# A decoder kernel of one core: the experts' rows joined inside the Taylor stage, and two weight banks instead of eight

### What is the reference?

```python
x = _layernorm(x + _L0_attn_ref(x, ...))        # three gated branches: compressed, selected, windowed
x = _layernorm(x + _L0_xattn_ref(x, ctx, ...))
x = _layernorm(x + _L0_ffn_ref(x, Wr, W1, W2))  # 8 experts with a capacity
x = _layernorm(x + _L1_attn_ref(x, ...))        # Taylor attention, 16 heads
x = _layernorm(x + _L1_xattn_ref(x, ...))
x = _layernorm(x + _L1_ffn_ref(x, ...))         # causal attention, then the banked MLP

# _L0_ffn_ref
comb = jnp.where(kept[:, None], eout[flat], t)
factor = jnp.where(kept, pmax, jnp.ones_like(pmax))
out = (comb * factor[:, None]).reshape(B, S, D)

# _L1_ffn_ref: BANK = 8, TOPK = 2; fc maps 128 to 512 features, pj 512 to 128
def bank_linear(x, s1, s2, mixw, logits):
    vals, idxs = jax.lax.top_k(logits, TOPK)
    coeffs = jax.nn.softmax(vals).astype(x.dtype)
    def member(w1, w2, wm, shift):
        h = blockdiag(x, w1, n_in)
        h3 = jnp.roll(h.reshape(-1, n_in, BLK), shift, axis=1)
        h = jnp.swapaxes(h3, 1, 2).reshape(sh + (in_f,)) @ wm.T
        return blockdiag(h, w2, n_out)
    outs = jax.vmap(member)(s1[idxs], s2[idxs], mixw[idxs], idxs % n_in)
    return jnp.einsum('k,k...->...', coeffs, outs)
```

### What does the change do?

- `combine` is gone. The gathers of the experts' rows, four batches to a semaphore, go to GpSimd's program of the Taylor stage. VectorE mixes, takes statistics and norms two batches ahead of the one that TensorE works on, and writes `xs` itself. The first eight and the last two batches of these two programs are written out, the others loop.
- The two chosen banks of each of the two matrices are found at the start of the cross stage and fetched by an indirect transfer from one table for each matrix, in which each bank lies already turned by its shift and block-diagonal. They are folded at the start of the feed-forward stage.
- In the first attention stage the order of work on TensorE and ScalarE is another.

```diff
@@ -139,6 +139,16 @@
         body(b, False, 2)
     body(n - 2, False, 1)
     body(n - 1, False, 0)
+def over_batch_peeled(eng, n, front, end, body):
+    for b in range(front):
+        body(b, b)
+    with eng.Fori(front, n - end) as b:
+        body(b, front)
+    for b in range(n - end, n):
+        body(b, b)
@@ -461,20 +471,20 @@
                 turn_shifted(b)
                 mask_turned()
                 importance(b)
+                if not last:
+                    turn_x(b + 1)
                 score_turned(b)
                 if not last:
-                    turn_x(b + 1)
+                    project(b + 1)
                 pick(b)
-                if not last:
-                    project(b + 1)
+                mix(b)
                 if not first:
                     turn_small(b - 1)
-                mix(b)
-                if not first:
-                    turn_o(b - 1)
                 if not last:
                     turn_q(b + 1)
                     turn_k(b + 1)
+                if not first:
+                    turn_o(b - 1)
                 score_small(b)
                 if not first:
@@ -543,21 +553,20 @@
             def body(b, first, last):
                 q2_out(b)
-                exps(b, 0)
                 if not last:
                     xT_out(b + 1)
+                exps(b, 0)
                 exps(b, 1)
+                oT_out(b)
                 if not first:
                     smallT_out(b - 1)
-                oT_out(b)
                 if not last:
                     new_values(b + 1)
                     gate_exp(b + 1)
+                    qT_out(b + 1)
+                    kT_out(b + 1)
                 if not first:
                     o_out(b - 1)
-                if not last:
-                    qT_out(b + 1)
-                    kT_out(b + 1)
                 small_exp(b)
             over_batch(act, NB, body)
...
@@ -816,6 +827,12 @@
             take_ctx(0)
             residual(0)
             take_x(1)
+            pool.wait_ge(s.bank_at, 1)
+            for n, table in enumerate((G.dram["f2_fc"], G.dram["f2_pj"])):
+                for t in range(TOPK):
+                    pool.indirect_dma_start(G.banks[:, n, t, :], None, table,
+                                            bass.IndirectOffsetOnAxis(ap=bank_at[:, n, t:t + 1], axis=0)).then_inc(G.banks_in, 16)
             def stage_rows(b, at, turn):
                 j = at % 4
@@ -1017,6 +1034,8 @@
                 act.wait_ge(inverted[u], b)
                 act.copy(den[:, PAIR * u:PAIR * (u + 1), :], den_ps[:, sums(u)].rearrange("p (n t) -> p n t", n=PAIR)).then_inc(den_out[u], 1)
+            act.wait_ge(s.two_in, 1)
+            act.activation(two[:], two[:], ACT.Exp).then_inc(s.two_out, 1)
             xT_out(0)
             q_out(0)
             k_out(0)
@@ -1092,6 +1111,22 @@
                 dve.wait_ge(s.rT_ps, b)
                 dve.tensor_scalar(xr[:], r[:], mv[:, 0:1], rstd[:], ALU.subtract, ALU.mult).then_inc(s.xr_ready, 1)
                 dve.tensor_scalar(G.x[:, b, :], r[:], mv[:, 0:1], rstd[:], ALU.subtract, ALU.mult).then_inc(s.x_out, 1)
+            own = Own(dve, s.own_bank, 8, 0)
+            dve.wait_ge(G.loaded["f2"], 16 * G.n_dma["f2"])
+            for n in range(2):
+                logits = G.f2_logits[:, n * BANK:(n + 1) * BANK]
+                own(dve.max(best[:, n], logits))
+                own(dve.max_index(best_at[:, n], best[:, n], logits))
+            dve.tensor_tensor(two[:], best[:, :, 0:2], spread(best[:, :, 0], 2, 2), ALU.subtract).then_inc(s.two_in, 1)
+            own(dve.tensor_copy(chosen[:], best_at[:, :, 0:2]))
+            own(dve.tensor_scalar(chosen[:], chosen[:], float(P), G.c_row[:], ALU.mult, ALU.add))
+            dve.tensor_copy(bank_at[:], chosen[:]).then_inc(s.bank_at, 1)
+            dve.wait_ge(s.two_out, 1)
+            own(dve.tensor_reduce(both[:], two[:], AX.X, ALU.add))
+            own(dve.reciprocal(both[:], both[:]))
+            dve.tensor_tensor(G.bank_part[:], two[:], spread(both[:], 2, 2), ALU.mult)
+            own.end()
             clip(0, 0)
             clip(0, 1)
...
-def combine(nc, G, results, gather_at, own_part, expert_part):
...
-            for b in range(NB):
-                if b >= RING:
-                    pool.wait_ge(s.mixed, 2 * (b - RING + 1))
-                pool.indirect_dma_start(back[:, b % RING, :], None, results,
-                                        bass.IndirectOffsetOnAxis(ap=gather_at[:, b:b + 1], axis=0)).then_inc(gathered[b % RING], 16)
-            pool.wait_ge(s.mean_ready, NB)
-            pool.tensor_scalar(rstd[:], mv[:, :, 1], LN_EPS, None, ALU.add).then_inc(s.eps, 1)
-            pool.wait_ge(s.eps, 1)
-            pool.tensor_tensor(rstd[:], rstd[:], G.c_mhalf[:].broadcast_to([P, NB]), ALU.pow).then_inc(s.rstd_ready, 1)
...
-            inner_products(0, 0)
-            for k in range(BANK):
-                inner_products(k, 1)
-                fold(k, 0)
-                if k + 1 < BANK:
-                    inner_products(k + 1, 0)
-                fold(k, 1)
...
-            def take_back(b):
-                dve.tensor_scalar(G.x[:, b, :], G.x[:, b, :], own_part[:, b:b + 1], None, ALU.mult).then_inc(s.mixed, 1)
-                dve.wait_ge(gathered[b % RING], 16 * (b // RING + 1))
-                dve.wait_ge(s.mixed, 2 * b + 1)
-                dve.scalar_tensor_tensor(G.x[:, b, :], back[:, b % RING, :], expert_part[:, b:b + 1], G.x[:, b, :],
-                                         ALU.mult, ALU.add).then_inc(s.mixed, 1)
-                dve.wait_ge(s.mixed, 2 * b + 2)
-                dve.bn_stats(stats[:, b, :], G.x[:, b, :]).then_inc(s.stats_ready, 1)
-            for k in range(BANK):
-                for n in range(2):
-                    dve.wait_ge(inner_done[n], k + 1)
-                    dve.wait_ge(used[n], k)
-                    dve.tensor_scalar(inner[n][:], inner_ps[n][:], weight[:, n, k:k + 1], None, ALU.mult).then_inc(inner_ready[n], 1)
-                    for b in range((2 * k + n) * NB // (2 * BANK), (2 * k + n + 1) * NB // (2 * BANK)):
-                        take_back(b)
-            for b in range(NB):
-                dve.wait_ge(s.stats_ready, b + 1)
-                dve.bn_aggr(mv[:, b, :], stats[:, b, :]).then_inc(s.mean_ready, 1)
-            for n, dst in enumerate((G.fc, G.pj)):
-                dve.wait_ge(used[n], BANK)
-                dve.tensor_copy(dst[:], sum_ps[n][:]).then_inc(s.folded, 1)
-            dve.wait_ge(s.folded, 2)
-            dve.wait_ge(s.rstd_ready, 1)
-            with dve.Fori(0, NB) as b:
-                dve.tensor_scalar(G.x[:, b, :], G.x[:, b, :], mv[:, b, 0:1], rstd[:, bass.ds(b, 1)], ALU.subtract,
-                                  ALU.mult).then_inc(s.x_out, 1)
-            dve.wait_ge(s.x_out, NB)
-def layer1_taylor(nc, G):
...
@@ -1503,9 +1372,18 @@
         @block.gpsimd
         def _(pool):
-            def take(b):
-                pool.wait_ge(s.xT_ps, b)
-                pool.tensor_copy(xs[:], G.x[:, b, :]).then_inc(s.xs_ready, 1)
+            def gather(t):
+                for b in range(4 * t, 4 * t + 4):
+                    pool.indirect_dma_start(back[:, b, :], None, results,
+                                            bass.IndirectOffsetOnAxis(ap=gather_at[:, b:b + 1], axis=0)).then_inc(gathered[t], 16)
+            def join_rsqrt(b):
+                own = Own(pool, s.join_var, 1, b)
+                pool.wait_ge(s.join_stats, b + 1)
+                own(pool.tensor_tensor(join_rstd[:], join_mv[:, 1:2], G.c_ln_eps[:], ALU.add))
+                pool.tensor_tensor(join_rstd[:], join_rstd[:], G.c_mhalf[:], ALU.pow).then_inc(s.join_rstd, 1)
+                own.end()
             def rsqrt_var(b):
                 own = Own(pool, s.own_var, 1, b)
@@ -1514,15 +1392,20 @@
                 pool.tensor_tensor(rstd[:], rstd[:], G.c_mhalf[:], ALU.pow).then_inc(s.rstd_ready, 1)
                 own.end()
-            take(0)
-            def body(b, first, last):
-                if not last:
-                    take(b + 1)
-                if not first:
+            gather(0)
+            join_rsqrt(0)
+            gather(1)
+            join_rsqrt(1)
+            def body(b, at):
+                if at + 2 < NB // 4:
+                    gather(at + 2)
+                if at >= 1:
                     rsqrt_var(b - 1)
-            over_batch(pool, NB, body)
+                if at + 2 < NB:
+                    join_rsqrt(b + 2)
+            over_batch_peeled(pool, NB, PEELED, 2, body)
             rsqrt_var(NB - 1)
         @block.tensor
@@ -1731,26 +1614,57 @@
                 dve.wait_ge(s.rstd_ready, b + 1)
                 dve.tensor_scalar(G.x[:, b, :], r[:], mv[:, 0:1], rstd[:], ALU.subtract, ALU.mult).then_inc(s.x_out, 1)
-            def body(b, first, last):
+            def join(b, at):
+                own = Own(dve, s.own_join, 2, b, G.spare[:])
+                if at:
```

(131 more changed lines are left out.)

101 lines of the change are left out of this document (1 added, 100 removed).

### Where does the old version spend its time?

How to read it: one execution, slowest core, us unless ns; L and a number is a source line. 1 busy time by engine, 2 the same in 40 slices (tenths; PEclk the granted TensorE clock), 3 DMA queues, 4 the chain that set the end, 5 groups by cost and what they waited for, 6 DMA issues and landing times. The chain is left out here.

```text
span 2345.0 us, 73078 instructions
## 1 busy us (share of the span) xinstructions
PE 2029.9 (87%) x30126; PEld 1507.2 (64%) x30126; DVE 1383.1 (59%) x3999; ACT 872.8 (37%) x1578; POOL 605.0 (26%) x1190
## 2 busy tenths in 40 slices
PE   2888888887999999778589999999789875999967
PEld 1666666665888888656467777777677762554435
DVE  1777776774566667623756666666454544666536
ACT  0433333333444444311034444444354442544422
POOL 1333323332112222301401111111222225555421
PEclk9999999998999999878889999999898986999989
DMA  6000000001000000022400000000000000000000
GB/s 243 1 0 0 0 0 0 0 0 46 2 4 8 5 6 4 9 59 80 130 1 0 0 0 0 0 0 0 2 0 0 0 1 1 0 0 0 0 1 36
DMA packets 30683, 37.52 MB, mean 16 GB/s; under 512 B 9195, under 2 KB 22164, under 8 KB 30088
## 3 DMA queue, kind: packets, MB, share of 16 engines
q1 hardware_dynamic: 28552, 32.35, 4.1%
q0 software_dynamic: 2048, 4.00, 0.6%
HBM read 27.10 MB, written 9.44 MB: 16 GB/s over the span
## 5 line engine op out<-in xcount | busy, mean ns | idle before, releaser
L1071 DVE RECIPROCAL x_rden<-x_den 128x256 f32<-128x256 f32 x64 | 112.2, 1753 | 62.5 <-ACT x_den L1018 60.2
L1712 DVE RECIPROCAL t_rden<-t_den 128x256 f32<-128x256 f32 x64 | 111.9, 1749 | 54.0 <-ACT t_den L1674 54.0
L1513 POOL TENSOR_TENSOR t_rstd<-t_mv,g_consts 128x1 f32<-128x1 f32 x32 | 33.6, 1048 | 399.8 <-DVE t_mv L1727 399.8
L2180 DVE TENSOR_REDUCE f_q_pad<-f_rows_ps 128x16 f32<-128x2048 f32 x32 | 73.4, 2293 | 76.1 <-PE f_rows_ps L1962 76.1
L1883 POOL TENSOR_TENSOR f_gain<-f_gain,g_consts 128x20 f32<-128x20 f32 x32 | 114.1, 3566 | 2.5
L2086 ACT ACTIVATE f_probs<-f_cols_ps 128x1024 f32<-128x1024 f32 x64 | 62.0, 1021 | 82.4 <-PE f_cols_ps L1980 82.4
L520 ACT ACTIVATE a_probs<-a_wide_ps 128x1024 f32<-128x1024 f32 x64 | 66.0, 1033 | 62.7 <-PE a_wide_ps L378 62.7
L2086 ACT ACTIVATE x_probs<-x_cols_ps 77x1024 f32<-77x1024 f32 x64 | 61.8, 1014 | 55.3 <-PE x_cols_ps L1985 55.3
L1667 ACT ACTIVATE t_w_a<-t_score_ps 128x1024 f32<-128x1024 f32 x64 | 65.5, 1023 | 40.5 <-PE t_score_ps L1574 38.8
L1705 DVE SCALAR_TENSOR_TENSOR t_w_a<-t_w_a,g_consts 128x1024 f32<-128x1024 f32 x64 | 77.1, 1204 | 2.2 <-ACT t_w_b L1668 2.2
L2180 DVE TENSOR_REDUCE x_q_pad<-x_rows_ps 128x16 f32<-128x1232 f32 x32 | 46.2, 1443 | 42.3 <-PE x_rows_ps L1962 42.3
(11 more groups left out here) (434 smaller groups left out, 5654.1 us busy)
## 6 DMA issues: line engine op xcount, KB each, us to landing
g_m_w<-in_m_w SPq DMA_DIRECT2D x2, 2048.0 KB, 17.6
expert_slots<-x_zero SPq DMA_DIRECT2D x8, 320.0 KB
m_tok<-expert_slots SPq DMA_DIRECT2D x8, 320.0 KB, 3.2
expert_results<-m_res SPq DMA_DIRECT2D x8, 320.0 KB, 2.8
g_x<-in_x SPq DMA_DIRECT2D x4, 512.0 KB, 5.6
m_fc_mix<-in_f_fc_mix SPq DMA_DIRECT2D x8, 256.0 KB
m_pj_mix<-in_f_pj_mix SPq DMA_DIRECT2D x8, 256.0 KB
m_pj_s<-in_f_pj_s SPq DMA_DIRECT2D x8, 256.0 KB
```

What stands on the lines that cost most here:

```text
L1071: dve.reciprocal(rden[:, PAIR * u:PAIR * (u + 1), :], den[:, PAIR * u:PAIR * (u + 1), :]).then_inc(inverted[u], 1)
L1712: dve.reciprocal(rden[:, PAIR * h:PAIR * (h + 1), :], den[:, PAIR * h:PAIR * (h + 1), :]).then_inc(inverted[h], 1)
L2180: dve.tensor_reduce(q_pad[:, par, :, :, HD].rearrange("p c l -> p l c"), rows_ps[:, :, 0:GROUPS * KEYS].rearrange("p l (c k) -> p l c k", ...
```

### How fast was the old version?

| | |
|---|---|
| median of 3 runs | 2346.97 us (2344.57 to 2349.32) |
| profiled execution | 2346.77 us |
| its span | 2345.0 us |
| TensorE busy | 2029.9 us (87%) |
| VectorE busy | 1383.1 us (59%) |
| ScalarE busy | 872.8 us (37%) |
| GpSimd busy | 605.0 us (26%) |
| mean granted TensorE clock | 0.941 of full speed |

### What did the forecast say?

The prediction took the serial block ahead of the Taylor stage to lie wholly on the path. Its terms, -67 + 24 + 4 + 2 - 6 = -43 us, gave 2304 us, range 2280 to 2328.

### Did it help?

New time over old: 0.9625, so faster.

| | before | after |
|---|---|---|
| median | 2348.14 us (2344.57 to 2350.2, 4 runs) | 2258.91 us (2252.99 to 2261.32, 4 runs) |
| span of the profiled execution | 2345.0 us | 2254.8 us |
| mean granted TensorE clock | 0.941 | 0.956 |

The ratio is 0.9625, 95% interval 0.9597 to 0.9653: 88 us less, between 81 and 95. The forecast was 2304 us, 2280 to 2328.

What follows compares the result with a forecast made beforehand.

Steps and rivals of the forecast that it cites:

- the block between the experts and the Taylor stage: Serial block ahead of the first Taylor input: wholly on the path, it disappears, so the Taylor stage begins 67 us earlier.
- the Taylor stage, +24 us forecast: Taylor stage: VectorE's added operations, some 2.3 us a batch, exceed its slack; 0.8 us for each of 30 batches.
- the first attention stage, 6 us forecast: First attention stage: new order fills waits, but ScalarE's copies gate the next transposes; 0.2 us a batch, 6 us gained.
- The two folds in the feed-forward stage: Feed-forward stage: folding two banks takes 12 us, mostly inside TensorE's 11.83 us wait; net cost 4 us.
- Choosing the banks: Start of the cross stage: choosing the banks there costs 2 us.
- strongest way to a slower kernel: Taylor stage: join delays the next batch's weighing, stretching batches by over 2.3 us, 74 us in all, about 2354 us; slower 0.03.

### Why was the prediction right about the direction and wrong about the size?

**Main cause of the gain.** 70 of the 90 us in the profiled executions come from the block between the experts and the Taylor stage: from the first gather to the first Taylor input it took 78.5 us and takes 8.7 us. The prediction took 67 us for it, by the right mechanism: all of it was on the path, because the next stage could start only behind its last norm. With the old attention order put back into the changed kernel, the gain was 58 us (52 to 65); the 70 us less 7 us of costs in later stages lie in that range.

**It takes both halves of the change.** In that block two chains ran side by side: the gathers with the mixing, and the fetch and fold of eight banks. With only two banks folded and all else as before, the kernel gained 9 us; with only the join (the gathers, the mixing and the norms) moved into the Taylor stage and eight banks kept, 18 us. The first leaves 32 gathers at 1.3 us and, behind them, the statistics, the power and 32 norms; the second leaves 47 us of folding ahead of the first gather. Together they gain about twice the sum of these. The prediction treated the block as one piece, which was right, since both chains go.

**How far the sum was off.** The profiled executions differ by 90 us, the prediction's sum was 43. Of the 47 us between them 19 lie in the Taylor stage and 15 in the first attention stage, the two steps below; 5 in the block, 2 in the last two stages, and 6 in the second cross stage, whose code didn't change.

**Step that failed: the Taylor stage, +24 us forecast, +5 us measured, nothing of it in the steady batches.** The prediction put VectorE's extra work at 2.3 us a batch, its slack at the 1.73 us for which it sat idle, and took 0.8 us a batch as the price, arguing that TensorE's weight load already waited for VectorE's product. Two things were off. The six operations hold VectorE for 1.76 us, with 0.20 us of idle time ahead of them: each is recorded with 0.18 to 0.35 us, not 0.35 throughout, and an operation that follows one it doesn't depend on starts 0.25 us behind it though it is recorded with 0.34 us. And the wait was that of the weight load, which runs ahead of the matmuls; it could grow from 0.45 to 0.66 us while the matmul behind it started on time. The batch takes 14.49 us in both kernels. That no slack is left in the loop was shown by adding two more such operations: a batch of the loop went to 15.01 us, and the stage became 10 us longer. In the batches whose programs are written out the same two operations cost nothing, 14.5 us a batch. So a price for each batch belongs to a kernel with more work than this one.

The 5 us of the stage lie at its ends, and they aren't shown to be the join's. The first batch is 3.1 us longer, with the granted clock at 0.77 of full speed over it in place of 0.89. But of the four kernels with the join in the Taylor stage only two have such a first batch (30.1 and 30.3 us, clock 0.77); the changed kernel with two more VectorE operations a batch took 27.2 us (0.88) and the one with the join moved and all else as before 26.6 us (0.90), against 27.0 us before. So this part goes with the clock and not with VectorE's work; what set the clock there stays open. The other part is that the next stage starts 2.7 us later behind the last norm: 6.0 to 6.2 us in all four kernels with the join moved, 3.2 us in the four without. The four with the join moved also have the written-out batches (the first eight and the last two). Whether the longer programs cause it wasn't tried.

**Term that was mis-sized: the first attention stage, 6 us forecast, 21 us measured.** The new order alone made the kernel 20 us faster (14 to 26). The prediction took 0.2 us a batch. It saw that waits such as TensorE's for GpSimd's product of the small probabilities would be filled, and that ScalarE's copies would then hold TensorE up. So it is in the trace: the waits for this product and for the selection went from 42 to 5 us over the stage, the one for ScalarE's copy of the new values from 1 to 27 us. It sized the order too small and left out the granted clock. A batch at full clock went from 15.05 to 14.7 us (residuals at 205.4, 220.5 and 235.5 us before, at 187.7, 202.4 and 217.1 us after), one with a spell at the lower clock from 16.4 to 16.2 us; the mean over all batches went from 15.76 to 15.05 us. So about half of the 0.7 us, 0.35 us a batch, is the order itself, and the other half is that fewer batches have a spell at the lower of the two levels (1.2 in place of 2.4 GHz): 15 of 29 before, 7 of 30 after (between 80 and 540 us). Before the change such a spell began at one of two waits. Eight began at the wait in front of the small probabilities and covered the mix; seven began at the 0.7 us wait for VectorE ahead of the second turning of the queries. After the change all seven begin at the second place, whose wait the change leaves as it was, and none at the new wait for ScalarE. Windows of the kernel before, engine TensorE (stretch, its us, busy us, instructions, granted clock):

```profile
306.00:307.00 1.00, 0.49 (x2) 1.00 0.00 0
307.00:308.00 1.00, 0.83 (x4) 0.62 0.00 0
308.00:309.00 1.00, 1.00 (x18) 0.50 0.00 0
...
310.00:311.00 1.00, 1.00 (x14) 0.68 0.00 0
```

TensorE was busy 0.49 us of the microsecond from 306 on, at full clock; at 307.2 us, at the end of its wait for the small probabilities, the clock fell to half for about 3 us, and that batch took 16.4 us in place of 15.05. The Trainium skill, page "TensorE: Matmul & The Clock Gate", section "HAM oscillation — how this bites in real kernels", describes such a pattern: a wait between groups of matmuls throttles the clock, and the next group starts cold. The waits in its example are for transfers and last 3 to 5 us; here the clock fell at waits of 0.7 us for other engines, and only in some of the batches that have them, so the trace agrees on the pattern and not on the length of the wait, and the measurement decides.

That the order carries the clock was shown both ways. The new order alone brought the stage's clock from 0.95 to 0.97 and the mean batch to 15.05 us; the old order put back into the changed kernel gave 0.94 and 15.78 us, with a spell in 16 of 29 batches. And the new order with the small probabilities turned ahead of the mix had 1.2 us of waiting ahead of the mix in each batch beside the 0.9 us for the new values that the changed kernel has too, the clock at 0.91 and a kernel 42 us slower than before. In it a full-clock batch took 15.7 us, and about every second batch had a spell twice as long, about 7 us, and took 18.4 us. Which feature of the waits brings a spell, their length, their number or their place, these kernels don't tell apart.

**Small terms.** The two folds in the feed-forward stage took 11.0 us, 12 forecast, mostly beside the 5.44 us power and the statistics; the last two stages together came out 1.9 us longer, 4 forecast. Choosing the banks was forecast at 2 us and cost nothing that can be seen: its first operations run while TensorE turns the first input, and the cross stage took 420.3 us from its first input to its last norm, as before.

**What stays open.** The second cross stage, whose code didn't change, was 6.1 us shorter in the profiled execution, and its mean granted clock was 0.92 in place of 0.90. In the other kernels it took between 287.3 and 293.8 us, so it moves by as much without any change. Whether the changed kernel earns part of these 6 us in each execution can't be told: the two parts timed alone sum to 78 us against 88, within their uncertainties. The prediction's strongest way to a slower kernel, that the join stretches each Taylor batch by 2.3 us, did not happen in any degree.

### What carries over to other kernels?

Before pricing extra work on an engine off the path, find the matmul that has to wait for its result and look at the matmul's own start, not at the weight load's wait; a load that waits while the matmuls keep their spacing still has slack. If two chains run side by side in a serial block, shortening one gives only the difference to the other, so look for the change that removes both (9 and 18 us alone, 58 together). Where TensorE idles several times in a batch, count the batches with a spell at the lower clock, see at which wait each begins, and price a removed wait by both; the order of two steps on an in-order engine moved this kernel by 60 us.

### What did the runs show of the hardware?

- A spell at the lower clock of about 3 us added 1.3 to 1.4 us to a batch before the change and 1.5 us after it. With the small probabilities turned first it added 2.7 us, because it lasted about 7 us.
- Two VectorE operations on 128x128 that don't depend on each other start 0.25 us apart though each is recorded with 0.34 us; two added ones cost 0.51 us a batch in the loop, not 0.68.
- In the loop VectorE sat idle 0.20 us ahead of the first operation of the join, in the written-out batches not at all; the product that TensorE waits for came 0.2 us earlier against the matmuls there.
- In the four kernels with the written-out programs of two engines, 6.0 to 6.2 us passed between the last norm of that stage and the next one's first input, in the four others 3.2 us.
